# Mixture-of-experts layers of a two-layer token tower: lower parts of the weights in place, more weight slots, another order of GpSimd's work, inner blocks by pairs

## The diff under test

- The lower part is written over the lower half of each float32 weight, so it needs no area of its own. Slots: four in layer 0 (the third and fourth in areas that the attention uses), five in layer 1.
- GpSimd makes a lower part in pieces of 1024 elements per partition. Experts 0 to 2 of layer 0 are made ahead of and between the scatters, experts 3 to 7 in the expert stage, then expert 0 of layer 1 ahead of the gathers; experts 1 and 2 of layer 1 follow after the norm of layer 1's attention, experts 3 to 7 in layer 1's expert stage.
- The expert loop of PE is unrolled, and so is GpSimd's.
- In layer 1 the inner blocks go by pairs, each pair in a bank of its own (four pairs, four banks); VectorE splits a pair with one instruction for each part; the second product takes the first six blocks of both halves of the output, then the last two. The scaling of the rows and the copies of the result rows go from VectorE to ScalarE.

```diff
+SLOTS = (4, 5)
+LANDED = ((0, 1, 2, 3), (0, 1, 4, 2, 3))
+PIECE = 1024
+AHEAD, BETWEEN = 1, 3
...
-        w_high = wslot[:].rearrange("p s n -> p (s n)").bitcast(BF16).rearrange("p (s n t) -> p s n t", s=2, t=2)[
-            :, :, :, 1]
...
+        on = ye[:].rearrange("p s a d -> p (s a d)").rearrange("p (h d) -> p h d", h=H0)
+        oT = xe[:].rearrange("p s a d -> p (s a d)").rearrange("p (f n) -> p f n", f=KF)
...
+        wflat = wslot[:].rearrange("p s n -> p (s n)")
+        w_at = ((wflat[:, 0:W0], wflat[:, W0:2 * W0], area_q[:, 0:W0], area_w[:, 0:W0]),
+                (wflat[:, 0:W1], wflat[:, W1:2 * W1], wflat[:, 2 * W1:3 * W1], area_w[:, 0:W1], area_w[:, W1:2 * W1]))
+        w_low, w_high = ([[a.bitcast(BF16).rearrange("p (n t) -> p n t", t=2)[:, :, part] for a in w_at[m]]
+                          for m in range(2)] for part in range(2))
...
+        w_load, w2_load = ([sem(f"{n}{s}") for s in range(SLOTS[1])] for n in ("w_load", "w2_load"))
+        def landed(L, e):
+            s = LANDED[L][e % SLOTS[L]]
+            return s, 16 * (e // SLOTS[L] + 1 + (E // SLOTS[0] if L == 1 and s < SLOTS[0] else 0))
+        low1_ready, low2_ready = sem("low1_ready"), sem("low2_ready")
...
+        def pair_at(p):
+            return ps[:, 1 + p, 0:2 * CAP].rearrange("p (a n) -> p a n", a=2)
+        def split_first_pe(pe, m, n, before=True, narrow=True):
             R, L = m.rows, m.layer
+            s = n % 2
             pe.wait_ge(m.xT_ready, n + 1)
-            pe.wait_ge(m.low1_ready, n + 1)
+            pe.wait_ge(low1_ready, E * L + n + 1)
             for f in range(KF):
                 if f == BEHIND and before:
                     rows_out_pe(pe, m, n - 1)
-                pe.wait_ge(m.hid_ready, KF * n + f + 1)
+                if L == 0:
+                    pe.wait_ge(m.hid_ready, KF * n + f + 1)
                 for j in range(2 if L == 0 else 1):
+                    to = ps[:, 1 + f % 4, j * R:(j + 1) * R] if L == 0 else pair_at(f // 2)[:, f % 2, :]
                     for k in range(KD):
                         o = (j * KD + k) * FF + f * P
-                        mm = product_parts(ps[:, 1 + f % 4, j * R:(j + 1) * R], s, o, w_low1[L], o,
-                                           x_parts[:, s, 0, k, :], x_parts[:, s, 1, k, :], k == 0, k == KD - 1,
-                                           narrow)
+                        mm = product_parts(to, L, n % SLOTS[L], o, x_parts[:, s, 0, k, :], x_parts[:, s, 1, k, :],
+                                           k == 0, k == KD - 1, narrow)
                 mm.then_inc(m.gu_full, 1)
-        def split_second_pe(pe, m, n, s, narrow=True):
+        def split_second_pe(pe, m, n, narrow=True):
             R, L = m.rows, m.layer
-            pe.wait_ge(m.low2_ready, n + 1)
-            for d in range(KD):
-                for f in range(KF):
-                    if d == 0:
-                        pe.wait_ge(m.hid_ready, KF * n + f + 1 + 4)
-                    o = f * D + d * P
-                    mm = product_parts(ps[:, (5, 7)[d], 0:R], s, SECOND[L] + o, w_low2, o,
-                                       h_parts[:, f, 0, :], h_parts[:, f, 1, :], f == 0, f == KF - 1, narrow)
-                mm.then_inc(m.y_full, 1)
+            pe.wait_ge(low2_ready, E * L + n + 1)
+            for blocks in (range(KF),) if L == 0 else (range(KF - 2), range(KF - 2, KF)):
+                for d in range(KD):
+                    for f in blocks:
+                        if d == 0 and L == 0:
+                            pe.wait_ge(m.hid_ready, KF * n + f + 1 + 4)
+                        elif d == 0 and f % 2 == 0:
+                            pe.wait_ge(m.hid_ready, PAIRS * n + f // 2 + 1)
+                        o = f * D + d * P
+                        mm = product_parts(ps[:, (5, 7)[d], 0:R], L, n % SLOTS[L], SECOND[L] + o,
+                                           h_parts[:, f, 0, :], h_parts[:, f, 1, :], f == 0, f == KF - 1, narrow)
+                    if f == KF - 1:
+                        mm.then_inc(m.y_full, 1)
...
+            if L == 0:
+                for f in range(KF):
+                    act.wait_ge(m.gu_full, KF * n + f + 1)
+                    act.wait_ge(m.hid_ready, KF * n + f + 1)
                     nc.scalar.activation(act_g[:, f % 4, :], ps[:, 1 + f % 4, 0:R], ACT.Silu).then_inc(m.g_ready, 1)
                     if f:
                         high(f - 1)
                 high(KF - 1)
+            else:
+                for p in range(PAIRS):
+                    act.wait_ge(m.gu_full, KF * n + 2 * p + 2)
+                    for a in range(2):
+                        f = 2 * p + a
+                        ins = nc.scalar.activation(pair_at(p)[:, a, :], pair_at(p)[:, a, :], ACT.Gelu_apprx_tanh,
+                                                   bias=w[:, V_B1 + f:V_B1 + f + 1])
+                    ins.then_inc(m.g_ready, 1)
...
+        def scale_rows_act(act, m, n, w, both=next_rows):
+            act.wait_ge(m.xT_full, n + 1)
+            for k in range(KD):
+                ins = nc.scalar.activation(both[:, k, :], both[:, k, :], ACT.Identity, scale=w[:, V_LNW + k:V_LNW + k + 1],
+                                           bias=w[:, V_LNB + k:V_LNB + k + 1])
+            ins.then_inc(m.x_f32, 1)
+        def split_rows_in_dve(dve, m, n, s, both=next_rows):
             if m.layer == 1:
-                for k in range(KD):
-                    ins = nc.vector.tensor_scalar(both[:, k, :], both[:, k, :],
-                                                  w[:, V_LNW + k:V_LNW + k + 1], w[:, V_LNB + k:V_LNB + k + 1],
-                                                  ALU.mult, ALU.add)
-                ins.then_inc(m.x_f32, 1)
                 dve.wait_ge(m.x_f32, n + 1)
+            else:
+                dve.wait_ge(m.xT_full, n + 1)
             high, low = x_parts[:, s, 0, :, :], x_parts[:, s, 1, :, :]
             nc.vector.tensor_copy(high, both).then_inc(m.x_high, 1)
             dve.wait_ge(m.x_high, n + 1)
             nc.vector.tensor_tensor(low, both, high, ALU.subtract).then_inc(m.xT_ready, 1)
+        def split_pairs_dve(dve, m, n):
+            def low(p):
+                dve.wait_ge(m.high_ready, PAIRS * n + p + 1)
+                nc.vector.tensor_tensor(h_parts[:, 2 * p:2 * p + 2, 1, :], pair_at(p), h_parts[:, 2 * p:2 * p + 2, 0, :],
+                                        ALU.subtract).then_inc(m.hid_ready, 1)
+            for p in range(PAIRS):
+                dve.wait_ge(m.g_ready, PAIRS * n + p + 1)
+                nc.vector.tensor_copy(h_parts[:, 2 * p:2 * p + 2, 0, :], pair_at(p)).then_inc(m.high_ready, 1)
+                if p:
+                    low(p - 1)
+            low(PAIRS - 1)
...
+            def next_rows(n):
+                pe.wait_ge(m.x_load[n % 2], 32 * ((n + 1) // 2))
+                rows_in_pe(pe, m, n % 2)
             more = overflow(pe, L)
+            split_first_pe(pe, m, 0, before=False, narrow=False)
+            pe.wait_ge(cnt_ready[L], 2)
+            next_rows(1)
             pe.wait_ge(T_taken[ROUTE_NORM[L]], NT + 1)
+            split_second_pe(pe, m, 0, narrow=False)
             cols_pe(pe, L, 1)
+            for n in range(1, E - 1):
+                split_first_pe(pe, m, n)
+                next_rows(n + 1)
+                split_second_pe(pe, m, n)
+                cols_pe(pe, L, n + 1)
             rows_out_pe(pe, m, E - 2)
+            split_first_pe(pe, m, E - 1, before=False)
+            split_second_pe(pe, m, E - 1)
...
         def moe_act(act, L):
             m, o = main[L], over[L]
+            if L == 1:
+                scale_rows_act(act, m, 0, vec[:, 0, :], first_rows)
             back_rows_act(act, L)
-            if L == 1:
-                act.sem_inc(m.g_ready, 4)
+            def rows_out(n):
+                rows_out_act(act, m, n, n % 2, 32 * (n // 2) + 32)
             for n in range(E):
                 split_expert_act(act, m, n, vec[:, n, :])
+                if L == 1:
+                    if n + 1 < E:
+                        scale_rows_act(act, m, n + 1, vec[:, n + 1, :])
+                    if 0 < n < E - 1:
+                        rows_out(n - 1)
                 if n == E - 1:
                     gates_act(act, L)
                 results_act(act, m, n, vec[:, n, :])
-            rows_out_act(act, m, E - 1, 1, 32 * (E // 2))
+                if n == E - 1 or (L == 1 and n == E - 2):
+                    rows_out(n)
...
+        def low_piece(L, e, first, end):
+            s, at = e % SLOTS[L], slice(first, end)
+            return nc.gpsimd.tensor_tensor(w_low[L][s][:, at], w_at[L][s][:, at], w_high[L][s][:, at], ALU.subtract)
+        def low_first(pool, L, e, first=0, end=None):
+            s, loaded = landed(L, e)
+            pool.wait_ge(w_load[s], loaded)
+            end = SECOND[L] if end is None else end
+            for c in range(first, end, PIECE):
+                ins = low_piece(L, e, c, c + PIECE)
```

(108 more changed lines are left out.)

62 lines of the change are left out of this document (6 added, 56 removed).

## The computation

```python
h = tok(x, weight)                                   # 512 x 256
h = h + attn0(layernorm(h))                          # 16 heads of 64
h = h + ffn0(layernorm(h))                           # top 2 of 8 experts
h = h + attn1(layernorm(h))                          # 16 heads of 16, cos/sin features
h = h + ffn1(layernorm(h))
# ffn0: g = x @ w1[e]; u = x @ w3[e]; eo = (silu(g) * u) @ w2[e]          (256 -> 1024 -> 256)
# ffn1: a = gelu(layernorm(x, ln_w[e], ln_b[e]) @ fc1_w[e] + fc1_b[e]); y = a @ fc2_w[e] + fc2_b[e]
# out = sum over the chosen experts of gate * alpha * y
```

## Baseline

| | |
|---|---|
| median of 3 runs | 371.45 us |
| the profiled execution: its time, its span | 374.7 us, 372.9 us |
| PE busy | 326.1 us (87%) |
| VectorE busy | 212.8 us (57%) |
| GpSimd busy | 187.4 us (50%) |
| ScalarE busy | 164.8 us (44%) |
| layer 0's experts, 118.9 to 203.0 us | PE busy 76.86 of 84.10 us, GpSimd 75.00 us |
| layer 1's experts, 294.5 to 352.0 us | PE busy 52.11 of 57.50 us, VectorE 44.81 us |

### Its profile

One profiled execution on the slowest core, in us unless ns is written; L12 is line 12 of the kernel. 1 busy time (PEld: TensorE's weight loads), 2 busy tenths in 40 slices (PEclk: granted clock), 3 DMA queues, 4 the chain that ended last, 5 costly groups with the idle time before them and its releaser, 6 DMA issues.

```text
span 372.9 us, 10592 instructions
## 1 busy us (share of the span) xinstructions
PE 326.1 (87%) x4224; PEld 275.3 (74%) x4239; DVE 212.8 (57%) x728; ACT 164.8 (44%) x406; POOL 187.4 (50%) x86
## 2 busy tenths in 40 slices
PE   4999999999986998897998999678787699999884
PEld 3878898788876998887988488455565597887662
DVE  1653224355337565454566640557878668788875
ACT  1146424454323444443454224898882345444440
POOL 0010860200303869899978510392144608879953
PEclk9999999999999999999999779999999689999998
DMA  7999920000000588889561283000001158989623
GB/s 262 426 405 428 425 104 2 31 0 2 28 0 31 179 302 323 346 327 347 205 260 53 82 320 134 0 5 4 2 33 33 56 156 292 302 287 299 250 69 120
DMA packets 15881, 64.59 MB, mean 173 GB/s; under 512 B 2912, under 2 KB 8032, under 8 KB 11104
## 3 DMA queue, kind: packets, MB, share of 16 engines
q1 hardware_dynamic: 14304, 59.83, 43.2%
q0 software_dynamic: 1536, 4.20, 3.5%
HBM read 54.65 MB, written 9.37 MB: 172 GB/s over the span
## 4 chain that ended last, share of the span: by engine, by line
PE 59%; DVE 11%; POOL 8%; DMA 7%; ACT 7%; issue 6%; POOLq 0%; SPq 0%; ACTq 0%; DVEq 0%
PE ps L548 8%; PE ps L911 8%; PE ps L913 6%; PE ps L912 6%; POOL area_q L1126 6%; DMA wslot<-blob_dram 4%; PE ps L555 4%; PE ps L606 4%; PE ps L583 4%; PE ps L1586 4%; DVE area_a L1455 3%; PE ps L1234 3%; PE ps L567 2%; ACT area_a L1432 2%; POOL area_y L703 2%
## 5 line engine op out<-in xcount | busy, mean ns | idle before, releaser
L911 PE MATMUL ps<-xeT,wslot 128*128 128x0 bf16 (+1 forms) x384 | 72.2, 227 | 14.3 <-POOL area_q L1126 4.9
L912 PE MATMUL ps<-xeT,wslot 128*128 128x0 bf16 (+1 forms) x384 | 71.8, 226 | 0.0
L1126 POOL TENSOR_TENSOR area_q<-wslot 128x4096 bf16<-128x4096 f32 x8 | 56.1, 7014 | 23.1 <-DMA wslot<-blob_dram 23.1
L1132 POOL TENSOR_TENSOR area_w<-wslot 128x2048 bf16<-128x2048 f32 x16 | 57.6, 3602 | 3.5 <-DMA wslot<-blob_dram 3.5
L911 PEld LDWEIGHTS ps<-xeT,wslot 128*128 128x128 bf16 x384 | 38.7, 101 | 21.2 <-issue 9.5
L913 PE MATMUL ps<-xeT,area_q 128*128 128x0 bf16 (+1 forms) x256 | 46.2, 224 | 0.0
L911 PE MATMUL ps<-hid,wslot 128*128 128x0 bf16 (+1 forms) x256 | 45.0, 221 | 0.2
L912 PE MATMUL ps<-hid,wslot 128*128 128x0 bf16 (+1 forms) x256 | 44.8, 220 | 0.0
L913 PE MATMUL ps<-hid,area_w 128*128 128x0 bf16 (+1 forms) x256 | 44.8, 220 | 0.0
L1126 POOL TENSOR_TENSOR area_w<-wslot 128x2048 bf16<-128x2048 f32 x8 | 28.8, 3601 | 31.0 <-DVE area_q L1287 20.3
L1000 DVE TENSOR_TENSOR ps<-act_g,ps 128x160 f32<-128x160 f32 x64 | 21.0, 328 | 34.7 <-ACT act_g L958 32.6
(11 more groups left out here) (191 smaller groups left out, 743.3 us busy)
## 6 DMA issues: line engine op xcount, KB each, us to landing
wslot<-blob_dram SPq DMA_DIRECT2D x24, 1024.0 KB, 6.7
wslot<-blob_dram SPq DMA_DIRECT2D x8, 2048.0 KB, 8.1
slots_dram<-hid SPq DMA_DIRECT2D x8, 544.0 KB, 11.1
xe<-slots_dram SPq DMA_DIRECT2D x14, 128.0 KB, 4.9
slots_dram<-ye SPq DMA_DIRECT2D x14, 128.0 KB, 5.0
area_x<-x_dram SPq DMA_DIRECT2D x4, 384.0 KB, 6.3
area_w<-wq_dram SPq DMA_DIRECT2D x1, 1024.0 KB, 9.1
area_w<-wk_dram SPq DMA_DIRECT2D x1, 1024.0 KB, 10.9
```

Of the source, the lines that this page charges most:

```text
L911: nc.tensor.matmul(out, w_high[:, s, high_at:high_at + P], x_high, start=first, stop=False)
L912: nc.tensor.matmul(out, w_high[:, s, high_at:high_at + P], x_low, start=False, stop=False)
L1126: nc.gpsimd.tensor_tensor(w_low1[L][:, s, :], wslot[:, s, 0:SECOND[L]], w_high[:, s, 0:SECOND[L]], ALU.subtract).then_inc(main[L].low1_rea ...
L1132: nc.gpsimd.tensor_tensor(w_low2[:, s, :], wslot[:, s, o:o + KF * D], w_high[:, s, o:o + KF * D], ALU.subtract).then_inc(main[L].low2_read ...
```

## On the chip

Change in run time: -1.0%.

| | before | after |
|---|---|---|
| median of 20 runs each | 375.95 us (368.13 to 380.06) | 368.0 us (363.99 to 373.29) |
| ratio, 95% interval | | 0.9896 [0.9866, 0.9926] |
| the profiled execution: time, span | 374.7, 372.9 us | 365.5, 363.9 us |
| its mean granted clock | 0.964 | 0.954 |
| PE, VectorE, GpSimd, ScalarE busy | 326.1, 212.8, 187.4, 164.8 us | 324.1, 199.1, 194.1, 172.3 us |

The kernel is faster by 1.0%, some 3.9 us of 371.5. The medians of all runs lie 8.0 us apart, because the ratio compares only the runs within 1.5% of their kernel's fastest, 8 of the 20 before and 17 of the 20 after; where runs have their clock on record, those compared have a median granted clock of 0.964 before and 0.942 after.

A forecast was written before the change was run, and what follows sets the result against it. PE was taken to set the pace with little slack, GpSimd's lower parts close behind in layer 0's experts. 371.5 - 6.1 (layer 0) - 3.3 (layer 1) = 362.1 us; predicted 362 us, between 354 and 370 us.

The forecast's parts named there:

- PE's waits in layer 0: Layer 0's experts: four waits for GpSimd (4.9 us) and the issue wait (1.2 us) go, 6.1 us less.
- 1.90 us a piece and 11.4 us an expert: GpSimd's lower parts in pieces of 1024, from 122 us: five experts end at 179 us, layer 1's part at 187 us.
- the feared slowdown: Writing lower halves in place costs GpSimd half as much again, gathers some 18 us late, about 383 us; slower by over 2%: 0.06.
- ahead of the gathers, even if these come 6 us earlier: End of layer 0's experts: GpSimd's parts end at 187 us, before the gathers at 200.8 us; no loss counted.
- the clock may move by a few microseconds either way: Where PE's clock drops may shift the time a few microseconds either way; not counted in the sum.
- the pairs take away 2.7 us of waits in layer 1: Layer 1's experts: pairs with banks of their own remove PE's wait for the hidden blocks' buffers, 2.7 us.
- the unrolled loop 0.65 us of issue: Layer 1's experts: half of PE's 1.3 us issue wait goes; with the hidden blocks' waits 3.3 us in all.
- two experts are split behind the norm: Layer 1, behind the norm: two experts' weights are split where GpSimd idles; no time counted for it.

The follow-up runs named there:

- PE kept busy: The kernel after, with 36 unused matmuls added on PE where it waits behind layer 0's experts; 366.19 us, 0.9838 of the kernel before.
- the pairs alone: The kernel before plus only layer 1's pairs and the row scaling and row copies on ScalarE, PE's loop not unrolled; 373.76 us, 6 runs, no ratio.

## Review

### Why the prediction was wrong: 9.4 us were forecast, 3.9 us came

**The main cause.** The change takes out of the expert stages what was forecast and more: layer 0's experts are 7.4 to 7.7 us shorter in the profiles (6.1 us forecast) and layer 1's 3.2 to 3.9 us (3.3 us forecast). Behind layer 0's experts a part is lost again, in two ways that the sum left out: a late norm (2.7 to 2.9 us) and a lower clock (an estimated 4 to 6 us between the runs compared).

First, the norm. The loads of two of layer 1's experts, newly issued at 178 to 182 us, still filled the DMA engines (busy share 0.98 at 186 to 190 us) when the store of expert 6's rows was issued. The gathers wait for this store (GpSimd idle 6.55 us), and the first norm of layer 1 comes 6.7 to 7.0 us behind the last copy of result rows instead of 4.0 us: 2.7 to 2.9 us. With these loads alone moved behind the gathers, the DMA engines were free then (0.02), the norm came at 4.55 us and the kernel took 364.4 us against after's 367 to 368 us. Its gain on the kernel before was 2.0%, 7.5 us, where the change as it stands has 3.9 us.

Second, the clock. The two kernels at an equal granted clock of 0.95 are 9.6 us apart (374.8 and 365.2 us of span), late norm included. But they don't run at an equal clock: the runs that the ratio compares have a median of 0.964 before and 0.942 after. The lines through the runs fall by 2.8 us for each 0.01 of clock before and by 1.9 us after, so this difference is worth 4 to 6 us by an estimate from them. It leaves 3.5 to 5.4 us of the 9.6 us, and the ratio measured 3.9 us. The clock is thus the larger loss. A late norm by itself can bring it down: in the kernel before, a delay of 2.5 us at the same place put the clock at 0.925 to 0.948 in all six runs (20 of 69 are so low without it) and raised the median by 4.2 us, of which 1.2 us are there at an equal clock. In the kernel after, that the late norm is why the clock is lower is likely and not shown in full. With the loads moved the median clock was 0.955, but the profiles show falls at this place with an early norm too, and in one of the two after the clock fell at 200.25 us, before PE's new wait began.

The timeline of ScalarE and VectorE, before:

```profile
206.86 0.36 ACT L888 COPY ye<-ps 32x256 f32<-32x256 f32 x1
```

```profile
206.68 2.05 DVE L711 SCALAR_TENSOR_TENSOR h<-area_y,g,h 128x256 f32<-128x256 f32 x4 [1.15 <-issue]
...
210.88 0.41 DVE L282 TENSOR_SCALAR xn<-h,mv,rstd 128x256 f32<-128x256 f32 x1 [0.30 <-POOL rstd L270]
```

and after:

```profile
197.87 0.36 ACT L899 COPY ye<-ps 32x256 f32<-32x256 f32 x1
```

```profile
201.68 1.00 DVE L716 SCALAR_TENSOR_TENSOR h<-area_y,g,h 128x256 f32<-128x256 f32 x2 [2.17 <-DMA area_y<-slots_dram,slot]
...
204.83 0.41 DVE L287 TENSOR_SCALAR xn<-h,mv,rstd 128x256 f32<-128x256 f32 x1 [0.37 <-POOL rstd L275]
```

Before, the gathered rows were there when VectorE reached them, and xn began 4.02 us behind the copy. After, VectorE waited 2.17 us for gathered rows, and xn began 6.96 us behind it. The copy is 9.0 us earlier, the norm only 6.0 us.

The Trainium skill states in "TensorE: Matmul & The Clock Gate", Part 1, that TensorE's clock is at 1.2 GHz after idling and that activity takes it to 2.4 GHz. The traces agree in part. Four profiles have the fall within PE's wait for the norm, and PE kept busy had a clock of 1.00 from 200 to 215 us; but in the first profile after it fell with PE 3.72 us of 5 busy. The low stretch was 200 to 214 us and 203 to 213 us in the two profiles after, 209 to 220 us in one of two before, and absent here in that of the pairs alone. The Trainium skill's "DMA: Bandwidth & Descriptors", in its section on queues, rings and completion order, has SyncE's transfers taken up in ring order on each DMA engine; this fits the small store behind the large loads, and no run here looked into a ring.

**Point by point.**
- It was forecast that PE's waits in layer 0, 4.9 us for GpSimd and 1.2 us for issue, go: right, and under-sized. The waits are gone and the stretch is 7.7 us shorter, 6.1 us were forecast. The 1.6 us more are not explained; unrolling PE's loop alone made the stretch 1.9 us longer. It was luck that they covered more than half of the late norm, so that the difference at an equal clock, 9.6 us, comes so near to the 9.4 us forecast.
- It was forecast that GpSimd needs 1.90 us a piece and 11.4 us an expert, and is done at 187 us: right. It measured 1.895 us, 11.14 us and 187.4 us. Writing the lower halves in place costs GpSimd nothing against the packed parts, so the feared slowdown did not come. (Its price of 383 us was added up loosely: with gathers 18 to 24 us late the forecast's own numbers give 380 to 386 us.)
- It was forecast that this is ahead of the gathers, even if these come 6 us earlier, so that nothing is lost there: this step failed. GpSimd was taken for the only thing that the gathers wait for. Once it was early (187.4 us), the store was what ended last, and the new loads had made it late: the gathers began at 193.9 us, and the norm came 2.7 to 2.9 us later behind the copy. The sum had this overlap at nothing.
- It was forecast that the clock may move by a few microseconds either way, and it was not counted: this step failed too, and it was the larger in the ratio. The clock of the runs compared went one way, from 0.964 to 0.942, an estimated 4 to 6 us.
- It was forecast that the pairs take away 2.7 us of waits in layer 1, and the unrolled loop 0.65 us of issue: the size of the sum was about right (3.2 to 3.9 us measured, 3.3 us forecast), the shares were not. The wait for hidden blocks only changed its place, from the buffers ahead of the first product to the second and third pair ahead of the second, 2.7 to 2.9 us. With the clock's loss taken out, unrolling PE's loop alone gave an estimated 2.4 us and the pairs alone 2.0 us, the whole change 3.1 to 3.6 us; as measured, in one profile each, they gave 0.8 and 0.1 us.
- It was forecast that two experts are split behind the norm, where GpSimd idles: right. They ran from 213.4 to 228.2 us and held up nothing. GpSimd kept busy through layer 1's experts left that stretch at 64.1 us, and 6 MB more of loads left it at 63.1 us, so neither gave the layer-1 gain.
- The forecast of 362 us started from 371.5 us, the median of three runs. The median of 20 is 375.95 us, so 4.5 us of the distance between 362.1 and the 368.0 us measured are the starting point's. By the medians of 20 the change gained 8.0 us, and 3.9 us by the ratio.

**What stays open:** the 1.6 us in layer 0; how much of the lower clock after is the late norm's; whether queue order or shared DMA engines made the store late; why the pairs alone, whose waits for hidden blocks fell by 1.2 us (2.7 to 1.5 us), are worth 2.0 us; and how the clock picks its places, since work given to PE behind layer 0 kept it high there (200 to 215 us), while in that run it fell at 250 and 280 us, with the time 366.2 us.

### What to carry to other kernels

When an engine stops being the one that a step waits for, ask what ends last there next, and what the freed time lets start: here prefetched weights went into the queue ahead of a 160 KB store on which the next stage hung. Try large prefetches behind the small transfers that something waits for; here that raised the gain by the ratio from 3.9 to 7.5 us. A few microseconds of delay between two dense stages on PE can cost more in clock than by themselves (a delay of 2.5 us: 4.2 us in the median, 1.2 us at an equal clock), so compare kernels at an equal granted clock before a gain is called lost.

### What the runs showed of the hardware

- GpSimd's subtraction with two-byte results written to every second two-byte place took 1.895 us for 128x1024; the packed one took 3.60 us for 128x2048 and 7.01 us for 128x4096.
- A loop on PE of three rounds, unrolled, gave 0.8 us of a 67 us stretch in layer 1 as measured in one profile, an estimated 2.4 us with the clock's loss taken out; in layer 0 the stretch was 1.9 us longer with it.
- A 160 KB store issued 7.5 us behind the last of four loads of 1 MB, with the DMA engines 0.98 busy, let its gather begin 4.8 us after its issue; with the engines free it was 3.2 us.
- The granted clock sorts the runs of the kernel before: 366 to 373 us of span at 0.964 and more, 374 to 381 us below 0.947; 0.01 of clock goes with 2.8 us, and with 1.9 us in the kernel after.
